# Eight of sixteen batches of a recurrent output transposed in blocks beside the last recurrent pass, and a reordered start of the diffusion stage

**Profile.** How to read it: one execution, slowest core, us unless ns; L and a number is a source line. 1 busy time by engine, 2 the same in 40 slices (tenths; PEclk the granted TensorE clock), 3 DMA queues, 4 the chain that set the end, 5 groups by cost and what they waited for, 6 DMA issues and landing times.

```text
span 1143.1 us, 15661 instructions
## 1 busy us (share of the span) xinstructions
PE 1125.9 (98%) x5308; PEld 932.2 (82%) x5308; DVE 671.6 (59%) x1522; ACT 559.0 (49%) x1030; POOL 411.6 (36%) x439
## 2 busy tenths in 40 slices
PE   8999999999999999999999999999999999999998
PEld 7784588887877878877888989888888888888887
DVE  5866877764566777778654545545444544544333
ACT  5888755547877666667222223312333514424222
POOL 4773122297848997516620222124210101001000
PEclk8999999999999999999999999999999999999999
DMA  9000000000000000001111101011010020021011
GB/s 348 3 1 0 1 1 0 0 1 1 1 1 1 1 1 1 1 1 37 38 37 38 37 18 37 18 38 33 1 37 16 22 74 33 5 73 37 18 57 38
DMA packets 32330, 31.56 MB, mean 28 GB/s; under 512 B 3089, under 2 KB 26386, under 8 KB 31378
## 3 DMA queue, kind: packets, MB, share of 16 engines
q1 hardware_dynamic: 32130, 30.81, 8.1%
q10 hardware_dynamic: 144, 0.02, 0.0%
HBM read 19.29 MB, written 11.53 MB: 27 GB/s over the span
## 4 chain that ended last, share of the span: by engine, by line
PE 69%; DVE 5%; ACT 2%; issue 0%; POOL 0%; POOLq 0%; DVEq 0%; ACTq 0%
PE bank L56 20%; PE bank L58 20%; PE bank L57 20%; PE bank L1554 3%; PE bank L1556 3%; PE bank L1555 3%; ACT lstm_tanh L1335 1%; DVE H L1377 1%; ACT lstm_gate_g L1330 1%; DVE bank L1369 0%; DVE lstm_cell L1371 0%; DVE bank L1377 0%; DVE lstm_hs_hi L1382 0%; DVE lstm_hs_lo L1384 0%; DVE lstm_cell L1364 0%
## 5 line engine op out<-in xcount | busy, mean ns | idle before, releaser
L191 POOL CAST HN_hi<-XN 128x512 fp32r<-128x512 f32 x62 | 38.0, 613 | 496.5 <-ACT XN L183 367.8
L1330 ACT ACTIVATE bank<-bank,lstm_bias 128x512 f32<-128x512 f32 (+2 forms) x164 | 105.7, 646 | 39.7 <-PE bank L58 38.5
L183 ACT ACTIVATE XN<-X,shift,rstd 128x128 f32<-128x128 f32 (+1 forms) x256 | 105.4, 487 | 5.5 <-DVE shift L175 4.8
L193 POOL TENSOR_TENSOR HN_lo<-XN,HN_hi 128x512 fp32r<-128x512 f32 x62 | 80.4, 1296 | 5.0
L56 PE MATMUL bank<-lstm_x_hi,WihT_hi 128*128 128x512 f32 (+2 forms) x190 | 75.3, 396 | 2.2 <-DVE lstm_hs_lo L1384 1.5
L1213 POOL TENSOR_TENSOR lstm_x_lo<-H,lstm_x_hi 128x512 fp32r<-128x512 f32 (+2 forms) x55 | 75.2, 1366 | 4.5
L58 PE MATMUL bank<-lstm_x_hi,WihT_lo 128*128 128x512 f32 (+2 forms) x190 | 73.2, 385 | 0.0
L57 PE MATMUL bank<-lstm_x_lo,WihT_hi 128*128 128x512 f32 (+2 forms) x190 | 73.0, 384 | 0.0
L2143 DVE SCALAR_TENSOR_TENSOR H_lo<-bank,H_hi 128x512 fp32r<-128x512 f32 x64 | 44.3, 692 | 38.6 <-ACT H_hi L2065 38.1
L1647 ACT ACTIVATE Z_hi<-H 128x512 fp32r<-128x512 f32 x16 | 10.2, 634 | 109.0 <-DVE H L1799 109.0
L1799 DVE TENSOR_TENSOR H<-bank,bias_w 128x384 f32<-128x384 f32 x64 | 35.5, 556 | 47.5 <-PE bank L1556 47.2
(11 more groups left out here) (330 smaller groups left out, 3350.1 us busy)
## 6 DMA issues: line engine op xcount, KB each, us to landing
block_rows<-H SPq DMA_DIRECT2D x14, 256.0 KB, 2.0
H<-block_rows SPq DMA_DIRECT2D x56, 64.0 KB, 2.0
block_rows<-S3T SPq DMA_DIRECT2D x14, 256.0 KB, 2.0
S_moved<-block_rows SPq DMA_DIRECT2D x56, 64.0 KB, 2.0
X<-x_dram SPq DMA_DIRECT2D x3, 1024.0 KB, 10.1
out_dram<-X SPq DMA_DIRECT2D x12, 256.0 KB, 2.3
H<-adj_dram SPq DMA_DIRECT2D x4, 256.0 KB, 4.4
AT_raw<-adjT_dram SPq DMA_DIRECT2D x1, 1024.0 KB, 15.1
```

What stands on the lines that cost most here:

```text
L183: last = nc.scalar.activation(XN[s][:, t], X[:, bass.ds(2 * of + s, 1), t].rearrange("p a f -> p (a f)"), ACT.Relu, bias=shift[:, s, t:t + ...
L193: eng.tensor_tensor(HN[s][1][:], XN[s][:], as_f32(HN[s][0][:]), ALU.subtract).then_inc(ln.ready[s], 1)
L1330: nc.scalar.activation(out[:, 0:w.cc(i)], bank[4 * s + g][:, 0:w.cc(i)], ACT.Tanh if g == G_ else ACT.Sigmoid, bias=lstm_bias[:, 4 * (w.p ...
```

**Starting point.**

- median of three runs (lowest to highest): 1144.5 us (1144.46 to 1144.81)
- the profiled execution's own time: 1144.85 us
- its span in the trace: 1143.1 us
- TensorE busy: 1125.9 us, 98%
- VectorE / ScalarE / GpSimd busy: 671.6 / 559.0 / 411.6 us
- 500 to 520 us (end of the recurrent stage): TensorE / VectorE / ScalarE / GpSimd busy: 20.00 / 14.12 / 12.55 / 0.00 us
- 520 to 546 us (head of the diffusion stage): the same: 25.00 / 23.03 / 17.22 / 20.22 us
- mean granted TensorE clock: 0.996

**Computes.**

```python
def _L1_gnn_ref(...):                       # second layer
    ...                                     # two graph convolutions give h
    for p in range(1, MAX_SKIP + 1):        # MAX_SKIP = 4: four recurrent passes
        wins = h[:, :nw * p, :].reshape(Bv * nw, p, Hd)
        last = _lstm_last(Wih[p - 1], Whh[p - 1], bih[p - 1], bhh[p - 1], wins)
        h = h.at[:, idx, :].set(last.reshape(Bv, nw, Hd))   # every p-th node
    return h

def _L2_gnn_ref(x, adj_mx, ...):            # third layer
    h = x @ fc_in_w.T + fc_in_b
    for _ in range(8):
        f = alph * 0.5 * (adj_mx @ h - h) + h @ w_eff - h + x0
        h = h + h_step * f
    return h

x = x + _L1_gnn_ref(relu(_layernorm(x)), ...)
x = x + _L2_gnn_ref(relu(_layernorm(x)), ...)
```

**Change tried.** Batches 0 to 7 of `H` no longer go through TensorE. In turn 1 of the last pass VectorE transposes them in blocks of 32 by 32, the sync engine moves the blocks through DRAM to their places (two batches at a time, in the space of the idle `HN` and `XN` tiles), and GpSimd adds them to `X`. TensorE transposes batches 8 to 11 at the end of the recurrent stage; then come cube tile 2, cube tile 3, and batches 12 to 15. In the diffusion head VectorE has eight additions instead of sixteen, the order of its list changes, ScalarE takes the first square root ahead of the first cube tile's copy, and GpSimd splits the first batch's rows ahead of the last part of the squared matrix.

```diff
@@ -111,7 +111,9 @@
         p1 = sb(top, "p1", [P, NT])
         p2 = sb(top, "p2", [P, NT])
         XN = [sb(top, f"XN{s}", [P, NT, D]) for s in range(2)]
+        XN_at = nc.sbuf_base - 4 * 2 * N
         HN = [sb2(top, f"HN{s}", [P, NT, D]) for s in range(2)]
+        HN_at = nc.sbuf_base - 4 * 4 * N
 
         def col(name, i=0):
             a, n = rows[name]
@@ -1134,8 +1136,8 @@
         def F_and_R(i):
             return C[:, STEPS - i, 0:2]
 
-        H_BANK = (0, 1, 2, 3, 4, 5, 3, 6, 7, 4, 5, 3, 6, 7, 6, 7)
-        H_EARLY = 6
+        H_BANK = {8: 0, 9: 1, 10: 2, 11: 3, 12: 4, 13: 5, 14: 3, 15: 6}
+        H_FIRST, H_EARLY = 8, 4
 
         FILL = bank[5]
 
@@ -1172,6 +1174,15 @@
             s_h = [sem(c, f"lstm_h_split_{s}") for s in range(2)]
             s_ht = sem(c, "l1_h_transposed")
             s_hx = sem(c, "l1_x_added")
+            EARLY = B // 2
+            e_turned = nc.alloc_sbuf_tensor_at("early_turned", [P, BLOCKS, 2, P], f32, offset=HN_at)
+            e_raw = [nc.alloc_sbuf_tensor_at(f"early_moved_{n}", [P, BLOCKS, 2, P], f32, offset=at)
+                     for n, at in enumerate((HN_at + 4 * 2 * N, XN_at))]
+            e_rows = [nc.dram_tensor(f"early_rows_{n}", (P, BLOCKS, 2 * P), f32, kind="Internal").ap() for n in range(2)]
+            s_et = sem(c, "early_blocks_turned")
+            s_el = sem(c, "early_blocks_in_dram")
+            s_em = sem(c, "early_blocks_moved")
+            s_ex = sem(c, "early_x_added")
 
             def h_turn(b):
                 for t in range(NT):
@@ -1179,7 +1190,7 @@
                 last.then_inc(s_ht, 1)
 
             def add_x(dve, b):
-                dve.wait_ge(s_ht, b + 1)
+                dve.wait_ge(s_ht, b - H_FIRST + 1)
                 xb = X[:, b].rearrange("p t f -> p (t f)")
                 nc.vector.tensor_tensor(xb, bank[H_BANK[b]][:], xb, ALU.add).then_inc(s_hx, 1)
 
@@ -1194,8 +1205,31 @@
                 for t in range(w.p):
                     summed[w.done(i, t)] = w.gates(i, t) + len(w.order(t))
 
+            @block.sync
+            def _(sp):
+                for k in range(EARLY // 2):
+                    sp.wait_ge(s_et, 2 * k + 2)
+                    if k >= 2:
+                        sp.wait_ge(s_em, 16 * BLOCKS * (k - 1))
+                    sp.dma_start(e_rows[k % 2], e_turned[:].rearrange("p b s x -> p b (s x)")).then_inc(s_el, 16)
+                    sp.wait_ge(s_el, 16 * (k + 1))
+                    if k == 1:
+                        sp.wait_ge(s_mp, STEPS)
+                    if k >= 2:
+                        sp.wait_ge(s_ex, 2 * (k - 1))
+                    for b in range(BLOCKS):
+                        sp.dma_start(e_raw[k % 2][b * STREAM:(b + 1) * STREAM].rearrange("p a s x -> p a (s x)"),
+                                     e_rows[k % 2][:, b].rearrange("(a p) x -> p a x", a=BLOCKS)).then_inc(s_em, 16)
+                sp.wait_ge(s_em, 16 * BLOCKS * (EARLY // 2))
+
             @block.gpsimd
             def _(pool):
+                def early_add(b):
+                    pool.wait_ge(s_em, 16 * BLOCKS * (b // 2 + 1))
+                    xb = X[:, b].rearrange("p t (a j) -> p t a j", a=BLOCKS)
+                    rows_b = e_raw[b // 2 % 2][:, :, b % 2].rearrange("p a (t j) -> p t a j", t=NT)
+                    nc.gpsimd.tensor_tensor(xb, rows_b, xb, ALU.add).then_inc(s_ex, 1)
+
                 def split_x(w, i, t, s):
                     n = w.done(i, t)
                     hi, lo = (w.view(part, i) for part in slot(w, i, t, s))
@@ -1250,6 +1284,10 @@
                             split_x(w, i, t, s)
                         if w.p == 3:
                             beside_p3(len(w.steps) * i + n)
+                        if w.p == SKIPS and i == 1 and n >= 5:
+                            early_add(n - 5)
+                for b in range(3, EARLY):
+                    early_add(b)
 
             @block.tensor
             def _(pe):
@@ -1317,9 +1355,7 @@
                 for w, i in turns:
                     turn(w, i)
                 pe.wait_ge(s_hf[0], spans[-1].done(spans[-1].ITERS - 1, SKIPS - 1) + 1)
-                for b in range(H_EARLY):
-                    if b == 4:
-                        pe.wait_ge(s_cell[1], LAST_CELL)
+                for b in range(H_FIRST, H_FIRST + H_EARLY):
                     h_turn(b)
 
             @block.scalar
@@ -1400,6 +1436,20 @@
                             new_h(*step_before)
                             split_h(*step_before)
                             new_cell(w, i, t, s)
+                        if w.p == SKIPS and i == 1:
+                            for b in EARLY_AT.get(n, ()):
+                                early_blocks(b)
+
+                EARLY_AT = {0: (0,), 1: (1,), 2: (2,), 3: (3,), 4: (4, 5), 5: (6, 7)}
+
+                def early_blocks(b):
+                    if b == 0:
+                        for stream in range(2):
+                            dve.wait_ge(s_hf[stream], spans[-1].done(0, SKIPS - 1) + 1)
+                    if b >= 2:
+                        dve.wait_ge(s_el, 16 * (b // 2))
+                    nc.vector.transpose(e_turned[:, :, b % 2].rearrange("p a (t i) -> p a t i", t=NT),
+                                        H[:, b].rearrange("p (t a j) -> p a t j", t=NT, a=BLOCKS)).then_inc(s_et, 1)
 
                 def chain_copy(i):
                     dve.wait_ge(s_chain, i + 1)
@@ -1419,7 +1469,6 @@
                         dve.wait_ge(s_p2, 1)
                         nc.vector.tensor_copy(p2[:], FILL[:, 0:NT]).then_inc(s_p2c, 1)
                     turn(w, i)
-                add_x(dve, 0)
                 new_h(*prior(spans[-1], spans[-1].ITERS, 0))
 
 
@@ -1600,32 +1649,26 @@
                         last = nc.tensor.transpose(bank[3 * s][:, t * P:(t + 1) * P], XN[s][:, t], ident[:])
                     last.then_inc(s_first, 1)
 
-                def h_turns(begin, end):
-                    for b in range(begin, end):
-                        before = [a for a in range(b) if H_BANK[a] == H_BANK[b]]
-                        pe.wait_ge(s_hx, before[-1] + 1)
-                        h_turn(b)
-
                 pe.wait_ge(s_gate[1], LAST_GATE)
                 cube_tile(2)
                 pe.wait_ge(s_hf[1], LAST_CELL)
                 cube_tile(3)
-                h_turns(6, 7)
-                for b in (7, 8):
-                    pe.wait_ge(s_pow3, b - 6)
-                    h_turn(b)
+                h_turn(12)
+                h_turn(13)
+                pe.wait_ge(s_hx, 4)
+                h_turn(14)
+                pe.wait_ge(s_pow3, 1)
+                h_turn(15)
                 pe.wait_ge(ln.ready[0], 2)
                 first_rows(0)
                 aggregate(bank[1][:], HN[0], PT).then_inc(s_y, 1)
-                h_turns(9, 14)
                 pe.wait_ge(s_p2lo, NT)
                 aggregate(bank[2][:], HN[0], P2T).then_inc(s_y, 1)
-                h_turns(14, B)
                 pe.wait_ge(ln.ready[1], 2)
-                pe.wait_ge(s_hx, 12)
+                pe.wait_ge(s_hx, 7)
                 first_rows(1)
                 y(0, 1)
-                pe.wait_ge(s_hx, B)
+                pe.wait_ge(s_hx, B - H_FIRST)
                 pe.wait_ge(s_mlo, 1)
                 with pe.Fori(0, QUADS - 1) as g:
                     quad(g, True)
@@ -1697,8 +1740,8 @@
                     act.wait_ge(s_th[s], LAST_CELL)
                 for u in range(NT):
                     nc.scalar.activation(P2T[0][:, u], P2f[:, u], ACT.Copy).then_inc(s_p2hi, 1)
+                ln_std(act, ln, 0)
                 cube_out(2)
-                ln_std(act, ln, 0)
                 nc.scalar.activation(P3T[0][:, 0], P3_first[:].rearrange("p t f -> p (t f)"), ACT.Copy).then_inc(s_p3hi, 1)
                 ln_apply(act, ln, 0, 0)
                 cube_out(3)
@@ -1745,9 +1788,10 @@
                         residual(g, 2 * h + 1)
 
                 for u in range(NT):
+                    if u == NT - 1:
+                        ln_split(pool, ln, 0, 0)
                     pool.wait_ge(s_p2hi, u + 1)
                     nc.gpsimd.tensor_tensor(P2T[1][:, u], P2f[:, u], as_f32(P2T[0][:, u]), ALU.subtract).then_inc(s_p2lo, 1)
-                ln_split(pool, ln, 0, 0)
                 pool.wait_ge(s_p3hi, 1)
                 nc.gpsimd.tensor_tensor(P3T[1][:, 0], P3_first[:].rearrange("p t f -> p (t f)"), as_f32(P3T[0][:, 0]),
                                         ALU.subtract).then_inc(s_p3lo, 1)
@@ -1861,20 +1905,16 @@
                     for b in range(begin, end):
                         add_x(dve, b)
 
-                add_x(dve, 1)
-                dve.wait_ge(s_hx, 2)
+                dve.wait_ge(s_ex, EARLY)
                 ln_first_stats(dve, ln)
-                add_x(dve, 2)
+                add_xs(8, 9)
                 ln_rstd(dve, ln, 0)
-                add_xs(3, 6)
-                dve.wait_ge(s_hx, 4)
+                add_xs(9, 14)
                 ln_stats(dve, ln, 1)
```

(4 more changed lines are left out.)

**Predicted.** The prediction took TensorE as the bound: 3.5 us of transposes freed, of which 3.0 us arrive because the bias rows end only that much sooner, added work hiding; 1144.5 - 3.0 = 1141.5 us, between 1140.1 and 1143.3.

**Outcome.** The edit hardly moved the run time (-0.3%).

| | before | after |
|---|---|---|
| median of seven runs each (lowest to highest), us | 1144.66 (1144.25 to 1145.99) | 1141.32 (1140.40 to 1142.67) |
| ratio after to before, with its 95% interval | | 0.997 (0.996 to 0.998) |
| span of the profiled execution, us | 1143.1 | 1139.0 |
| TensorE / VectorE / GpSimd busy, us | 1125.9 / 671.6 / 411.6 | 1121.0 / 673.8 / 423.0 |

The changed kernel is faster by 3.3 us in the medians. The timeline after shows the border of the stages, which answers to the earlier trace rows: start, duration, engine, line, instruction, count, and in brackets the idle time before it.

A forecast was written before the change was run, and what follows sets the result against it.

The forecast's parts named there:

- the delay expected on GpSimd: Diffusion head: GpSimd's part of the bias rows comes about 0.9 us later, one squared-matrix part now standing behind the first split.
- TensorE is the bound, and 32 transposes of 0.11 us free 3.5 us: Border of the stages: TensorE's instructions run without a gap; 32 of 64 transposes go, freeing 3.5 us.
- the first `w` tiles end on VectorE behind the bias rows, and these start near 539.0: Diffusion head: VectorE could begin the bias rows some 3.5 us sooner, but GpSimd's first row is out near 539.0.
- the bias rows end 3.0 us sooner, near 544.9, and TensorE gives 0.5 us back as a longer wait: Diffusion head: bias rows end near 544.9 instead of 547.82, saving 3.0 us; TensorE waits away the rest of its 3.5 us.
- the added work hides: Last pass: 0.70 us block transposes fit VectorE's tanh waits; GpSimd's eight additions finish some 3 us before VectorE needs them.
- the strongest way to the other side, 0.70 us for each block transpose: Last pass: eight block transposes each delay their recurrent step 0.70 us, adding 5.6 us against 3.0 saved: 1147.1 us; slower 0.08.

**Why the prediction came out right, and where its account was off.**

The forecast was 1141.5 us, between 1140.1 and 1143.3; measured were 1141.32 us against 1144.66, ratio 0.997 (0.996 to 0.998). The total was right, in part by luck: the engine named as the bound was the wrong one, the delay expected on GpSimd did not come, and the term for the bias rows was 1 us too small, while a later start of the head and medians closer together than the profiled executions took that back.

**The main cause.** Before the change the head of the diffusion stage was bound by VectorE's list: at the third tile of the products `w`, which takes the PSUM bank of the first and needs it read by VectorE, TensorE stood 1.36 us waiting. VectorE had 16 additions of `H` to `X` to do, and the bias rows and the low parts of `y` stood behind them in its order. Taking eight additions off VectorE's list is what made any gain possible. With TensorE's 32 transposes put back and VectorE's list kept short, the kernel still took 0.9977 (0.9968 to 0.9987) of the time before. With the eight additions put back and TensorE's list kept short it gained nothing: 1.0019 (1.001 to 1.0029). With both put back it was as before: 1.0007 (0.9997 to 1.0017). In the traces, the distance from the border of the stages (the first transpose of `H` on TensorE) to the third `w` tile was 31.76 us before, 29.41 with VectorE's list alone short, 32.00 with TensorE's alone short, 31.85 in the changed kernel with both long again, and 26.92 with both short. The two cuts do not add: the first 2.35 us come with VectorE's short list, and only then do TensorE's transposes give another 2.49 us. The times show the first part by themselves. The second rests on the traces, as the interval with TensorE's transposes put back (0.9968 to 0.9987) and that of the changed kernel (0.996 to 0.998) overlap.

**Step: TensorE is the bound, and 32 transposes of 0.11 us free 3.5 us.** The size was right: putting them back took up a wait of 0.89 us and moved the tile by 2.49 us, 3.4 us in all. The bound was not. That TensorE is busy without a gap at the border of the stages tells nothing of the head that follows, because the wait that ends the head stood over 30 us later, and it was for VectorE. The forecast's own sum did use that wait, but it took TensorE's work for the gain and VectorE's shorter list only for what lets it arrive; the shorter list gains 2.35 us with all of TensorE's work in place.

**Step: the first `w` tiles end on VectorE behind the bias rows, and these start near 539.0.** The path was right. The start, 539.10 instead of 542.22, was met by two misses that cancel. GpSimd's part of these rows was to come 0.9 us later because one part of the squared matrix now stands behind the first split; it came 0.83 us later, but the border itself had moved by 0.82 us. Counted from the border it began after 17.90 us, and after 17.89 before, so the new order delayed nothing there, and VectorE began after 19.09 us where the forecast amounts to 19.8 (539.0 - 519.19).

**Step: the bias rows end 3.0 us sooner, near 544.9, and TensorE gives 0.5 us back as a longer wait.** This term was mis-sized. They ended at 543.79, 4.03 us sooner: they began 3.12 us sooner and, with the two block transposes between them, took 4.69 us instead of 5.60. They took 4.7 to 4.9 us in every trace with VectorE's short list and 5.6 to 6.4 in every one with the long list; what shortens them no run isolates. TensorE's wait shrank from 1.36 to 0.89 us instead of growing. From the border the head was 4.84 us shorter, not 3.0. The profiled execution gave 0.82 us of that back ahead of the head, a term that the forecast did not have; 0.56 us of it is a slower pace of TensorE in the last turn, which the kernel before with only the two reorderings shows as well.

**Step: the added work hides.** This was right. Without the block transposes, the moves and GpSimd's additions the head was 26.91 us instead of 26.92, and the last turn of the recurrent pass 36.18 us instead of 36.16. The median without them was 1140.36 us, 1.0 us below that of the changed kernel, with overlapping intervals, so the times do not rule out a cost of up to 1 us; the traces show none. The steps with two block transposes took up their slip in the wait for the next gate. GpSimd was done 1.96 us before VectorE read its batches, where some 3 us were forecast.

**Step: the strongest way to the other side, 0.70 us for each block transpose.** This did not happen: one block transpose in a step stood in a wait for the tanh of the same length, and the last turn was no longer with them than without. A nearer danger was not named. With TensorE's list short and eight additions put back on VectorE, TensorE waited 4.76 us at the third `w` tile, and behind that wait the granted clock was 0.50, that is 1.2 of 2.4 GHz, for some 5 us; the third and fourth tiles then took 5.49 us instead of 3.14. The Trainium skill, "TensorE: Matmul & The Clock Gate", Part 1, says that an idle TensorE falls to half its clock and that activity brings it back; the trace agrees, with 0.50 behind the wait of 4.76 us and 1.00 behind those of 0.89 to 1.50 us.

The two reorderings, ScalarE's square root and GpSimd's split taken forward, gave nothing by themselves in the kernel before (1.0003, 0.9994 to 1.0013). Whether they give something once VectorE's list is short was not tried, and neither was the place of the two cube tiles.

**What to carry to other kernels.**

Where a stage has a chain on one engine and a dense list on another, look for the wait that ends last in the stage and read whose list it is, even if another engine is busy 98% of the span: here the removal of TensorE work alone gave nothing, and that of VectorE work alone 2.35 us. Such a list also costs in more than one place: with TensorE's work in place and eight additions more on VectorE, TensorE waited 0.38 and 1.03 us early in the head and 1.07 us at its end, where it otherwise waited only 0.40 us. Work that takes time from both lists is best moved whole, since each cut is worth only what the other list lets through. A cut of TensorE work that opens a wait of several microseconds can also cost the clock: behind a wait of 4.76 us it was 2.35 us in the profiled execution, more than the 1.36 us that the tile waited before the cut.

**What the runs showed of the hardware that was not expected.**

A small VectorE instruction can stand for as long as a GpSimd instruction beside it. The layer norm's shift (128 x 8, two inputs in SBUF) takes 0.168 us in the middle of its 32 executions. In the changed head one took 2.59 us and ended with GpSimd's `Ms_lo` (535.28 + 2.67 = 537.95), as the timeline shows; with the transposes put back it took 2.56 us in the same place, with the early work left out 2.58:

```profile
535.28 2.67 POOL L1800 TENSOR_TENSOR Ms_lo<-chain,Ms_hi 128x1152 fp32r<-128x1152 f32 x1
535.39 2.59 DVE L177 SCALAR_TENSOR_TENSOR shift<-mv,rstd 128x8 f32<-128x8 f32 x1
```

The Trainium skill, "SBUF — State Buffer", section "SBUF: two separate sides", says that a VectorE instruction with two SBUF inputs and a GpSimd instruction that reads SBUF exclude each other for a whole instruction. This pair agrees. With VectorE's long list the same instruction fell behind `Ms_lo` and took 0.46 to 0.76 us; no run moved the two apart with the short list, so what the collision costs the head was not measured.

TensorE's pace at a full granted clock is not one number: products of 512 columns started 0.229 us apart in the last turn of the profiled execution of the kernel before and 0.233 us apart in those of the changed kernel and of all five experiments, with and without the early work. Over that turn this makes 0.56 us, and no run here shows what decides it.
